# A residual MLP's second projection, turned so that tokens lie on partitions

## The chip, the cores and the metric

The kernel runs on one core of a Trainium2 chip. The metric is the device time of one execution, in microseconds (us). The engines named here are TensorE (PE for its products, PEld for its weight loads), VectorE (DVE), ScalarE (ACT), GpSimd (POOL) and SyncE (SP), which issues the transfers.

## The reference, cut to what matters

One transformer layer over 8 sequences of 1024 tokens with 128 features. The first half is causal linear attention followed by an MLP of width 512, the second half a mixture of 16 experts. Each half has its own shift, scale and gate per sequence, made from a conditioning vector.

```python
h = _layernorm(x) * (1 + ca) + sa
x = x + ga * attn_ref(h)          # inside: h1 = h + attention; h1 + f2(gelu(f1(norm(h1)))) + f2_b
h = _layernorm(x) * (1 + cb) + sb
x = x + gb * ffn_ref(h)           # mixture of experts, top 4 of 16, plus a shared expert
```

The change is about the term `ga * (f2(gelu(...)) + f2_b)`, where `ga` is one row of 128 numbers per sequence, clamped away from zero.

## The kernel before, in words

The work goes in 8 steps. A step takes 512 tokens of each of two sequences (`q` = 0, 1), as four tiles of 128 tokens. Four stages run beside each other in the loop `iteration(c, s, p, m)`: `c` is the step whose experts are computed, `s` the one whose attention and MLP run, `p` the one whose queries and keys are made, `m` the one whose first norm is taken. Nine iterations cover the 8 steps: in the first there is no `c`, in the seventh and eighth no `m` (called steps 6 and 7 here, counting `s` from 0). Steps 1 to 5 have all four stages and are called the middle steps.

An iteration is 20 slots `n`. Slots 1 to 17 each carry one expert unit: two up projections (`c_up`, lines 329 to 331, three products each, since every weight and input is split into a high and a low part), silu on ACT (L768), its product with the second projection on DVE (`gu`, L1176), the routing weights spread over the tokens on PE (`c_comb`, L529), their product on DVE (`hid`, L1185), and the down projection two slots later (`c_down`, L540). Slot 8 is the shared expert: its up projection goes to the bank `psC` and waits until `hid` of slot 7 has read that bank; its silu is L770 and its product L1172. Slot 6 (`MLP_SLOT`) also holds the MLP: `a_f1` and `a_f2` in turn on PE, gelu on ACT (L731).

Before, the second projection keeps features on partitions: `f2` is the stationary operand, 512 tokens of `gf` stream by (L467). ACT then copies the sum with the gate as scale and the gated bias (`a_y2`, L739), PE transposes that copy back into `psR` (`a_y2T`, L472, eight 128x128 transposes in slot 7), and DVE adds it to `xg` (`a_X`, L1095). `xg` is made on POOL: `a_gate_x1` (L879) multiplies the attention's residual by the gate, `a_mix` (L885) adds the input rows `xb`. The statistics of `X` (`a_stats3`, L958) and its norm follow.

The order is written out by hand and is fixed on every engine. On DVE slot 6 begins with the first norm of step `m`: statistics (L958), their aggregate (L963), `m_u` (L989); in every second middle step the clamp of gate rows (L1198 to L1204); then the first half of `m_h` (L1002), which waits for `rstd` and `hb` from POOL, and only then `gu` of slot 6. On POOL slot 6 is `inv_std` (L859 to L865) on that aggregate, two `hb` (L875), and four `xg` operations.

Of the kernel before, what the change touches and what calls it, by code (L numbers as in the profile page):

```python
# [50 lines left out]
def layer_kernel(nc, a):  # L51
# [4 lines left out]
    with ExitStack() as ctx:  # L56
# [27 lines left out]
        gaf2b = sb("gaf2b", [P, NSEQ])  # L84
# [99 lines left out]
        def qk_bank(p, q):  # L184
# [21 lines left out]
            state_ready u2_ready u2b_ready u2T_ps u2hi u2lo x1_gated xg_ready f1_ps gelu_done f2_ps y2_ready  # L206
            y2T_ps X_ready Xo_ready u3_ready u3b_ready u3T_ps h2_ready h2hi h2lo gate_ps tanh_done route parts_ready
# [5 lines left out]
         state_ready, u2_ready, u2b_ready, u2T_ps, u2hi, u2lo, x1_gated, xg_ready, f1_ps, gelu_done, f2_ps, y2_ready,  # L213
         y2T_ps, X_ready, Xo_ready, u3_ready, u3b_ready, u3T_ps, h2_ready, h2hi, h2lo, gate_ps, tanh_done, route, parts_ready,
# [31 lines left out]
        def wide(row, n=TILES):  # L246
# [79 lines left out]
        def _(pe):  # L326
# [240 lines left out]
            def iteration(c, s, p, m):  # L567
                for n in range(2 * ALLU + 2):
                    mlp = n == MLP_SLOT and s is not None
                    shared = unit(c, n)[1] == UNITS  # L570
                    if mlp:
                        if c is None:
                            pe.wait_ge(s_weights, 3)
                            pe.wait_ge(moe_in, 16 * len(MOE))
# [275 lines left out]
        def _(pool):  # L850
# [56 lines left out]
            split_lo(1)  # L907

            def iteration(c, s, p, m):
                for n in range(2 * ALLU + 2):  # L910
# [7 lines left out]
                    if s is not None and n == MLP_SLOT:  # L918
# [29 lines left out]
        def _(dve):  # L948
# [310 lines left out]
            gates, gate_signs = modc[:, GA:GB + 1:GB - GA, :], rank[:, 0:2 * NSEQ].rearrange("p (j b) -> p j b", j=2)  # L1259
            sign_of(gates, gate_signs)  # L1260
            chain(clamp(gates, gate_signs))
            dve.tensor_scalar(gaf2b[:, :], modc[:, GA, :], vecs[:, F2B:F2B + 1], None, ALU.mult)
# [173 lines left out]
```

## Time and profile before

| | |
|---|---|
| time, median of 3 runs (lowest to highest) | 681.45 us (679.61 to 683.44) |
| the profiled execution: its time, its span | 683.17 us, 681.4 us |
| TensorE products busy, share of the span | 644.9 us, 95% |
| DVE busy | 518.4 us, 76% |
| ACT busy | 299.7 us, 44% |
| POOL busy | 159.9 us, 23% |
| mean granted TensorE clock | 0.958 of full |

The span is the time from the first to the last instruction. Busy TensorE time holds the time that products take to run through, so that 95% is not an engine at its peak. Rows of a timeline are read as start, duration, engine, line, operation, what it writes and reads, how many like it were merged; a bracket at the end is the idle time before it and what ended it. Starts of products that queue behind a longer one are the moment of issue, which can lie a little ahead of the moment at which the array is free.

### The profile page before, as it was taken

To read this page: it belongs to the slowest core of one execution; us is meant where nothing else is said; L and a number is where in the kernel's file an instruction comes from. 1 tells how busy PE (TensorE), PEld (TensorE's weight loads), DVE (VectorE), ACT (ScalarE), POOL (GpSimd) and SP (SyncE) were. 2 spreads that over 40 slices of the span, in tenths; PEclk is the share of its full clock that TensorE was granted. 3 is DMA by queue.
4 is the path that set the end of the run, shared out by engine and by line. 5 is a ranking of instruction groups with operands and counts; after the bars stand their busy time and mean duration, and the time that the engine had idled before them with its cause. 6 is when DMAs were issued, how large, how long until landed. Compare 5 with 4: busy or idle time off the path is not lost.

```text
span 681.4 us, 8796 instructions
## 1 busy us (share of the span) xinstructions
PE 644.9 (95%) x2808; PEld 424.4 (62%) x2808; DVE 518.4 (76%) x1644; ACT 299.7 (44%) x508; POOL 159.9 (23%) x202
## 2 busy tenths in 40 slices
PE   6668799999999999999999999999989997999997
PEld 4444566666666766666666767666656665667664
DVE  7889867988778877988779887988764877267554
ACT  4605635543465345543464344543455433442321
POOL 2445221521143021520143021520150203110000
PEclk9759779999999999999999999999989999899999
DMA  7210300000300030000300030000200011000100
GB/s 240 62 31 1 94 1 0 1 8 9 109 0 1 15 108 2 0 3 15 109 1 0 17 100 10 1 0 16 78 0 0 16 42 37 1 0 16 46 6 27
DMA packets 29647, 20.89 MB, mean 31 GB/s; under 512 B 2144, under 2 KB 27680, under 8 KB 29600
## 3 DMA queue, kind: packets, MB, share of 16 engines
q1 hardware_dynamic: 29600, 20.33, 9.6%
q8 instruction: 22, 0.36, 0.2%
q14 instruction: 25, 0.20, 0.1%
HBM read 11.93 MB, written 4.19 MB: 24 GB/s over the span
## 4 chain that ended last, share of the span: by engine, by line
PE 79%; DVE 10%; ACT 5%; issue 2%; POOL 1%; ACTq 0%; DVEq 0%; POOLq 0%
PE psCY L540 17%; PE psAB L329 11%; PE psAB L331 9%; PE psAB L330 9%; PE psR L467 7%; PE psCY L529 5%; PE psR L429 3%; PE psR L434 2%; PE psR L483 2%; PE psP L408 2%; PE psR L425 2%; PE psR L358 2%; DVE un L969 1%; PE psR L490 1%; PE psP L372 1%
## 5 line engine op out<-in xcount | busy, mean ns | idle before, releaser
L768 ACT ACTIVATE g<-psAB 128x512 f32<-128x512 f32 x128 | 76.4, 597 | 172.7 <-PE psAB L331 171.6
L540 PE MATMUL psCY<-hid,w 128*128 128x512 f32 (+1 forms) x288 | 148.9, 605 | 0.1
L1176 DVE TENSOR_TENSOR gu<-psAB,g 128x512 f32<-128x512 f32 x128 | 87.9, 687 | 71.3 <-ACT g L768 39.8
L329 PE MATMUL psAB<-h_h,w_h 128*128 128x512 f32 x256 | 131.3, 513 | 0.0
L331 PE MATMUL psAB<-h_l,w_h 128*128 128x512 f32 x256 | 102.1, 399 | 0.0
L330 PE MATMUL psAB<-h_h,w_l 128*128 128x512 f32 x256 | 101.7, 397 | 0.0
L1185 DVE TENSOR_TENSOR hid<-psCY,gu 128x512 f32<-128x512 f32 x128 | 88.0, 687 | 10.1 <-PE psCY L529 8.0
L329 PEld LDWEIGHTS psAB<-h_h,w_h 128*128 128x128 f32 x256 | 48.8, 190 | 31.6 <-issue 19.5
L467 PE MATMUL psR<-gf,f 128*128 128x512 f32 x128 | 64.0, 591 | 0.0
L731 ACT ACTIVATE gf<-psAB,f1bias 128x512 f32<-128x512 f32 x64 | 43.1, 686 | 42.6 <-PE psAB L331 30.7
L330 PEld LDWEIGHTS psAB<-h_h,w_l 128*128 128x128 f32 x256 | 49.0, 191 | 20.3 <-issue 14.1
L540 PEld LDWEIGHTS psCY<-hid,w 128*128 128x128 f32 (+1 forms) x288 | 51.4, 190 | 16.1 <-issue 8.6
L529 PE MATMUL psCY<-combT,sel 128*128 128x512 f32 x128 | 56.0, 437 | 0.8 <-ACT combT L759 0.4
L331 PEld LDWEIGHTS psAB<-h_l,w_h 128*128 128x128 f32 x256 | 48.7, 190 | 11.5
L889 POOL TENSOR_TENSOR h_l<-h2T,h_h 128x512 fp32r<-128x512 f32 x16 | 20.6, 1286 | 125.0 <-ACT h_h L750 125.0
L1002 DVE SCALAR_TENSOR_TENSOR h<-u,rstd_x,modr 128x128 f32<-128x128 f32 x64 | 37.2, 644 | 5.7 <-issue 5.6
L329 PE MATMUL psAB<-u2T_h,f_h 128*128 128x512 f32 x48 | 35.8, 747 | 2.7 <-ACT gf L731 2.1
L529 PEld LDWEIGHTS psCY<-combT,sel 128*128 128x128 f32 x128 | 24.3, 190 | 18.2 <-ACT combT L759 6.1
L859 POOL TENSOR_TENSOR ve_x<-mv_x,eps 128x8 f32<-128x8 f32 x16 | 3.4, 210 | 136.9 <-DVE mv_x L963 136.9
L358 PE MATMUL psR<-ident,un 128*128 128x128 f32 x128 | 19.0, 295 | 14.4 <-DVE un L969 14.1
L467 PEld LDWEIGHTS psR<-gf,f 128*128 128x128 f32 x128 | 24.0, 188 | 8.6 <-issue 3.6
L664 ACT ACTIVATE u<-h,shift_h,rstd_h 128x128 f32<-128x128 f32 x52 | 21.4, 485 | 16.8 <-POOL shift_h L865 16.8
(227 smaller groups left out, 1101.2 us busy)
## 6 DMA issues: line engine op xcount, KB each, us to landing
xa<-in_x SPq DMA_DIRECT2D x16, 256.0 KB, 4.1
xb<-in_x SPq DMA_DIRECT2D x16, 256.0 KB, 4.4
Xo<-X SPq DMA_DIRECT2D x8, 512.0 KB, 3.2
out<-o SPq DMA_DIRECT2D x16, 256.0 KB, 2.3
X<-in_w1T SPq DMA_DIRECT2D x1, 512.0 KB, 4.7
Xo<-in_w3T SPq DMA_DIRECT2D x1, 512.0 KB, 5.5
w<-in_w2T SPq DMA_DIRECT2D x1, 512.0 KB, 6.3
y<-in_sel SPq DMA_DIRECT2D x1, 512.0 KB, 5.3
```

The source lines that it names most:

```text
L329: pe.matmul(out, w_h, x_h, start=start, stop=False)
L330: pe.matmul(out, w_l, x_h, start=False, stop=False)
L331: return pe.matmul(out, w_h, x_l, start=False, stop=stop)
L358: last = pe.transpose(bank[:, t * P:(t + 1) * P], src[:, t, :], ident[:, :])
L467: pe.matmul(psR[:, q, :], f2[:, j, :], gf[:, i % GF, :], start=(j == 0), stop=(j == FC - 1)).then_inc(f2_ps, 1)
L529: pe.matmul(psC[:, :], sel[:, uu, :], combT[:, q, :], start=True, stop=True).then_inc(comb_ps, 1)
L540: pe.matmul(psY[:, :], w2[rows, uu, :], hid[rows, n % 3, :], start=(n % ALLU == 0), stop=(n % ALLU == ALLU - 1)).then_inc(w2_ps, 1)
L731: act.activation(gf[:, i % GF, :], (psA, psB)[i % 2][:, :], ACT.Gelu, bias=f1bias[:, i % FC:i % FC + 1]).then_inc(gelu_done, 1)
L768: act.activation(g[:, n % 2, :], psA[:, :], ACT.Silu).then_inc(silu_done, 1)
L1002: last = dve.scalar_tensor_tensor(out=h[:, q, t, :], in0=u[:, q, t, :], scalar=rstd["x"][:, k:k + 1], in1=modr[:, ROW_SA, seq(m, q), :], o ...
L1176: dve.tensor_tensor(gu[:, n % 2, :], psB[:, :], g[:, n % 2, :], ALU.mult).then_inc(gu_ready, 1)
L1185: dve.tensor_tensor(hid[:, n % 3, :], psC[:, :], gu[:, n % 2, :], ALU.mult).then_inc(hid_ready, 1)
```

## The change

The operands of the second projection change places: each 128x128 tile of `gf` is now the stationary operand, and the weights stream by, so that the result has tokens on partitions, as `X` needs it. The gate is multiplied into the weights beforehand on POOL (`a_f2g`: `f2g` for each sequence, made once in two steps, and `gf2b`, the gated bias row). The bias row is added to the input rows `xb` on DVE (`a_xb`, two additions at the head of slot 6), and POOL's `a_mix` waits for that instead of the load. The copy on ACT and the transposes on PE are gone; `a_X` waits for the projection itself, and its first half with its statistics moves from slot 7 to the end of slot 6. A broadcast load of the bias row joins the loads at the start, the gate's clamp on columns goes, and `m_h` also waits for `u1_ready`.

```diff
--- before.py
+++ after.py
...
+        f2g = sb("f2g", [P, 2, 2, FC, P])
+        f2b_row = sb("f2b_row", [P, D])
+        gf2b = sb("gf2b", [P, 2, 2, D])
...
@@ tensor engine
             def a_f2(s, i):
                 q, j = i // FC, i % FC
                 pe.wait_ge(gelu_done, 2 * FC * s + i + 1)
-                pe.matmul(psR[:, q, :], f2[:, j, :], gf[:, i % GF, :], start=(j == 0), stop=(j == FC - 1)).then_inc(f2_ps, 1)
-
-            def a_y2T(s, q):
-                pe.wait_ge(y2_ready, 2 * s + q + 1)
+                if j == 0:
+                    pe.wait_ge(f2g_ready, 2 * (s // 2) + q + 1)
                 for t in range(TILES):
-                    last = pe.transpose(psR[:, q, t * P:(t + 1) * P], y2[:, q, t * P:(t + 1) * P], ident[:, :])
-                last.then_inc(y2T_ps, 1)
+                    cols = slice(t * P, (t + 1) * P)
+                    last = pe.matmul(psR[:, q, cols], gf[:, i % GF, cols], f2g[:, s // 2 % 2, q, j, :],
+                                     start=(j == 0 and t == 0), stop=(j == FC - 1 and t == TILES - 1))
+                last.then_inc(f2_ps, 1)
...
@@ scalar engine
-            def a_y2(s, q):
-                act.wait_ge(f2_ps, 2 * FC * s + FC * q + FC)
...
-                act.activation(y2[:, q, :], psR[:, q, :], ACT.Identity, scale=modc[:, GA, bass.ds(b, 1)],
-                               bias=gaf2b[:, bass.ds(b, 1)]).then_inc(y2_ready, 1)
...
-                            if i == (6 if c is not None else 5):
-                                a_y2(s, 0)
                         if c is not None:
                             c_silu(c, n)
-                        a_y2(s, 1)
...
@@ gpsimd
+            def a_f2g(s, q):
+
+                rows = modr[:, ROW_GA, seq(s, q), :]
+                pool.wait_ge(s_modr, NSEQ // 2 + 1 + s // 2)
+                if s:
+                    pool.wait_ge(f2_ps, 2 * FC * (s - 2))
+                pool.tensor_tensor(f2g[:, s // 2 % 2, q, :, :], f2[:, :, :], wide(rows, FC), ALU.mult).then_inc(f2g_ready, 1)
+                pool.tensor_tensor(gf2b[:, s // 2 % 2, q, :], f2b_row[:, :], rows, ALU.mult).then_inc(gf2b_ready, 1)
+
             def a_mix(s, q):
 
                 pool.wait_ge(x1_gated, 2 * s + q + 1)
-                pool.wait_ge(xb_in[q], 16 * s + 16)
+                pool.wait_ge(xb_ready, 2 * s + q + 1)
...
+            pool.wait_ge(moe_in, 16 * len(MOE))
+            for q in range(2):
+                a_f2g(0, q)
...
+                    if s and s % 2 == 0 and n in (2, 3):
+                        a_f2g(s, n - 2)
...
@@ vector engine
+            def a_xb(s, q):
+                dve.wait_ge(xb_in[q], 16 * s + 16)
+                dve.wait_ge(gf2b_ready, 2 * (s // 2) + q + 1)
+                dve.tensor_tensor(xb[:, q, :, :], xb[:, q, :, :], wide(gf2b[:, s // 2 % 2, q, :]), ALU.add).then_inc(xb_ready, 1)
+
             def a_X(s, q):
-                dve.wait_ge(y2T_ps, 2 * s + q + 1)
+                dve.wait_ge(f2_ps, 2 * FC * s + FC * q + FC)
                 dve.wait_ge(xg_ready, 2 * s + q + 1)
...
                     if n == MLP_SLOT and s is not None:
+                        a_xb(s, 0)
+                        a_xb(s, 1)
...
-                    if s is not None and n == 7:
+                    if s is not None and n == MLP_SLOT:
                         a_X(s, 0)
                         a_stats3(s, 0)
+                    if s is not None and n == 7:
                         if c is None:
                             m_h(m, 0)
                         a_X(s, 1)
```

DVE, a middle step without gate rows, the head of slot 6, before (`u2T_l` closes slot 5, `st_x` and `mv_x` are the statistics of step `m`, `u` is `m_u`):

```order
L1086 TENSOR_TENSOR u2T_l<-psR,u2T_h 128x512 [waits u2hi]
L958 BN_STATS st_x<-xa 128x6 [waits xa_in0]
L958 BN_STATS st_x<-xa 128x6 x3
L958 BN_STATS st_x<-xa 128x6 [waits xa_in1]
L958 BN_STATS st_x<-xa 128x6 x3
L963 BN_AGGR mv_x<-st_x 128x2 [waits stats_x]
L963 BN_AGGR mv_x<-st_x 128x2 x7
```

The same place now:

```order
L1084 TENSOR_TENSOR u2T_l<-psR,u2T_h 128x512 [waits u2hi]
L1089 TENSOR_TENSOR xb<-xb,gf2b 128x512 [waits gf2b_ready,xb_in0]
L1089 TENSOR_TENSOR xb<-xb,gf2b 128x512 [waits gf2b_ready,xb_in1]
L955 BN_STATS st_x<-xa 128x6 [waits xa_in0]
L955 BN_STATS st_x<-xa 128x6 x3
L955 BN_STATS st_x<-xa 128x6 [waits xa_in1]
L955 BN_STATS st_x<-xa 128x6 x3
L960 BN_AGGR mv_x<-st_x 128x2 [waits stats_x]
```

The two additions stand ahead of the statistics and of all that follows in slot 6.

DVE, the same step, from `gu` of slot 6 to the second half of `X`, before:

```order
L1176 TENSOR_TENSOR gu<-psAB,g 128x512 [waits w3_ps,silu_done]
L1185 TENSOR_TENSOR hid<-psCY,gu 128x512 [waits comb_ps,gu_ready]
L1002 SCALAR_TENSOR_TENSOR h<-u,rstd_x,modr 128x128 [waits u_ready,hb_ready,rstd_x]
L1002 SCALAR_TENSOR_TENSOR h<-u,rstd_x,modr 128x128 x3
L1176 TENSOR_TENSOR gu<-psAB,g 128x512 [waits w3_ps,silu_done]
L1185 TENSOR_TENSOR hid<-psCY,gu 128x512 [waits comb_ps,gu_ready]
L1095 TENSOR_TENSOR X<-psR,xg 128x512 [waits Xo_ready,xg_ready,y2T_ps]
L958 BN_STATS st_X<-X 128x6 [waits X_ready]
L958 BN_STATS st_X<-X 128x6 x3
L1095 TENSOR_TENSOR X<-psR,xg 128x512 [waits xg_ready,y2T_ps]
```

The same place now:

```order
L1179 TENSOR_TENSOR gu<-psAB,g 128x512 [waits w3_ps,silu_done]
L1188 TENSOR_TENSOR hid<-psCY,gu 128x512 [waits comb_ps,gu_ready]
L1000 SCALAR_TENSOR_TENSOR h<-u,rstd_x,modr 128x128 [waits u1_ready,u_ready,hb_ready,rstd_x]
L1000 SCALAR_TENSOR_TENSOR h<-u,rstd_x,modr 128x128 x3
L1098 TENSOR_TENSOR X<-psR,xg 128x512 [waits Xo_ready,xg_ready,f2_ps]
L955 BN_STATS st_X<-X 128x6 [waits X_ready]
L955 BN_STATS st_X<-X 128x6 x3
L1179 TENSOR_TENSOR gu<-psAB,g 128x512 [waits w3_ps,silu_done]
L1188 TENSOR_TENSOR hid<-psCY,gu 128x512 [waits comb_ps,gu_ready]
L1098 TENSOR_TENSOR X<-psR,xg 128x512 [waits xg_ready,f2_ps]
```

The first half of `X` and its statistics now stand ahead of `gu` and `hid` of slot 7 instead of behind them.

PE, the end of slot 6 and slot 7 of a middle step, before (`psR<-gf,f` is the second projection, `psR<-ident,y` the transposes):

```order
L467 MATMUL psR<-gf,f 128x512 [waits gelu_done] x2
L329 MATMUL psAB<-h_h,w_h 128x512 [waits silu_done]
L330 MATMUL psAB<-h_h,w_l 128x512
L331 MATMUL psAB<-h_l,w_h 128x512
L329 MATMUL psAB<-h_h,w_h 128x512 [waits gu_ready]
L330 MATMUL psAB<-h_h,w_l 128x512
L331 MATMUL psAB<-h_l,w_h 128x512
L472 MATMUL psR<-ident,y 128x128 [waits y2_ready]
L472 MATMUL psR<-ident,y 128x128 x3
L472 MATMUL psR<-ident,y 128x128 [waits y2_ready]
L472 MATMUL psR<-ident,y 128x128 x3
L529 MATMUL psCY<-combT,sel 128x512 [waits hid_ready]
```

The same place now:

```order
L473 MATMUL psR<-f2g,gf 128x128 [waits gelu_done]
L473 MATMUL psR<-f2g,gf 128x128 x3
L473 MATMUL psR<-f2g,gf 128x128 [waits gelu_done]
L473 MATMUL psR<-f2g,gf 128x128 x3
L331 MATMUL psAB<-h_h,w_h 128x512 [waits silu_done]
L332 MATMUL psAB<-h_h,w_l 128x512
L333 MATMUL psAB<-h_l,w_h 128x512
L331 MATMUL psAB<-h_h,w_h 128x512 [waits gu_ready]
L332 MATMUL psAB<-h_h,w_l 128x512
L333 MATMUL psAB<-h_l,w_h 128x512
L531 MATMUL psCY<-combT,sel 128x512 [waits hid_ready]
```

Eight products of 128 columns stand where two of 512 stood, and the eight transposes are gone. In both, TensorE runs a product of this type as two products and two weight loads.

## Rows read from the trace of the kernel before

**Rows 1.** The page's part 1: busy time of each engine, share, instructions.
```profile
PE 644.9 (95%) x2808; PEld 424.4 (62%) x2808; DVE 518.4 (76%) x1644; ACT 299.7 (44%) x508; POOL 159.9 (23%) x202
```

**Rows 2.** Timeline of DVE, step 4: start, us, line, operation, count, idle before.
```profile
356.57 5.30 DVE L1002 SCALAR_TENSOR_TENSOR h<-u,rstd_x,modr 128x128 f32<-128x128 f32 x4 [2.82 <-issue]
361.80 0.68 DVE L1176 TENSOR_TENSOR gu<-psAB,g 128x512 f32<-128x512 f32 x1
...
363.12 1.13 DVE L1002 SCALAR_TENSOR_TENSOR h<-u,rstd_x,modr 128x128 f32<-128x128 f32 x4
364.17 0.68 DVE L1176 TENSOR_TENSOR gu<-psAB,g 128x512 f32<-128x512 f32 x1
365.11 0.69 DVE L1185 TENSOR_TENSOR hid<-psCY,gu 128x512 f32<-128x512 f32 x1 [0.26 <-PE psCY L529]
365.72 0.68 DVE L1095 TENSOR_TENSOR X<-psR,xg 128x512 f32<-128x512 f32 x1
366.44 0.87 DVE L958 BATCH_NORM_STATS2 st_X<-X 128x6 f32<-128x128 f32 x4
```

**Rows 3.** Timeline of POOL, step 4.
```profile
351.56 0.20 POOL L859 TENSOR_TENSOR ve_x<-mv_x,eps 128x8 f32<-128x8 f32 x1 [8.90 <-DVE mv_x L963]
...
356.44 1.27 POOL L879 TENSOR_TENSOR xg<-x,modr 128x512 f32<-128x512 f32 x1
...
360.46 1.27 POOL L885 TENSOR_TENSOR xg<-xg,xb 128x512 f32<-128x512 f32 x1
```

**Rows 4.** Timeline of PE, step 4: the shared expert, then the next spread.
```profile
366.79 0.39 PE L330 MATMUL psCY<-h_h,w_l 128*128 128x512 f32 x1
...
368.82 0.50 PE L529 MATMUL psCY<-combT,sel 128*128 128x512 f32 x1
```

**Rows 5.** The chain that ended last, step 4: start, us, what.
```profile
356.75 0.86 PE psR L467 x2
...
363.90 0.88 PE psR L472 x8
```

**Rows 6.** Timeline of PE, step 5: products with 128x128 tiles as weights.
```profile
416.94 1.95 PE L372 MATMUL psP<-wv,u1T 128*128 128x128 f32 x16
418.64 0.48 PE L329 MATMUL psAB<-h_h,w_h 128*128 128x512 f32 x1
418.96 0.39 PE L330 MATMUL psAB<-h_h,w_l 128*128 128x512 f32 x1
419.19 0.39 PE L331 MATMUL psAB<-h_l,w_h 128*128 128x512 f32 x1
```

**Rows 7.** The one addition of DVE with both operands in SBUF, 128x512: ns.
```profile
L1284 DVE TENSOR_TENSOR f_l<-g,f_h x1: 674/674/674, 41.6 to 41.6; 128x512 fp32r<-128x512 f32 x1
```

**Rows 8.** Timeline of step 1, DVE, then PE: the same places.
```profile
133.77 0.68 DVE L1176 TENSOR_TENSOR gu<-psAB,g 128x512 f32<-128x512 f32 x1
...
135.99 0.39 PE L330 MATMUL psCY<-h_h,w_l 128*128 128x512 f32 x1
...
138.23 0.50 PE L529 MATMUL psCY<-combT,sel 128*128 128x512 f32 x1 [0.22 <-DVE hid L1172]
```

**Rows 9.** Timeline of steps 6 and 7, DVE and POOL: the second norm.
```profile
496.57 5.05 DVE L969 TENSOR_SCALAR un<-x,mv_x,rstd_x 128x128 f32<-128x128 f32 x4
...
500.27 1.26 POOL L885 TENSOR_TENSOR xg<-xg,xb 128x512 f32<-128x512 f32 x1
...
575.79 3.15 DVE L969 TENSOR_SCALAR un<-x,mv_x,rstd_x 128x128 f32<-128x128 f32 x4 [0.77 <-POOL rstd_x L862]
```

**Rows 10.** Timeline of step 0: PE's wait for gelu, DVE's second `X`.
```profile
61.92 0.50 PE L329 MATMUL psAB<-u2T_h,f_h 128*128 128x512 f32 x1 [1.63 <-ACT gf L731]
...
69.02 0.69 DVE L1095 TENSOR_TENSOR X<-psR,xg 128x512 f32<-128x512 f32 x1 [0.60 <-PE psR L472]
```

**Rows 11.** Step 6: PE's wait for the second norm; busy times and PEclk behind it.
```profile
501.67 1.97 PE L358 MATMUL psR<-ident,un 128*128 128x128 f32 x8 [2.40 <-DVE un L969]
...
501.60:505.20 3.60, 3.53 (x11) 2.63 (x12) 2.96 (x6) 1.05 (x1) 2.43 (x2) 0.55 0.00 0
```

More of the change, by code:

```diff
@@ L83, in layer_kernel @@
         modc = sb("modc", [P, 4, NSEQ])
-        gaf2b = sb("gaf2b", [P, NSEQ])
         bqk = sb("bqk", [P, 1])
@@ L205, in layer_kernel @@
             kT_ready v_ps v_ready kt_ps kt_ready sc_ps sc_ready num_ps den_ready rden_ready x1_ready state_sum
-            state_ready u2_ready u2b_ready u2T_ps u2hi u2lo x1_gated xg_ready f1_ps gelu_done f2_ps y2_ready
-            y2T_ps X_ready Xo_ready u3_ready u3b_ready u3T_ps h2_ready h2hi h2lo gate_ps tanh_done route parts_ready
+            state_ready u2_ready u2b_ready u2T_ps u2hi u2lo x1_gated xg_ready f1_ps gelu_done f2_ps f2g_ready gf2b_ready xb_ready
+            X_ready Xo_ready u3_ready u3b_ready u3T_ps h2_ready h2hi h2lo gate_ps tanh_done route parts_ready
             parts_ps combT_ready w1_ps w3_ps comb_ps silu_done gu_ready hid_ready w2_ps y_ready
@@ L212, in layer_kernel @@
          kT_ready, v_ps, v_ready, kt_ps, kt_ready, sc_ps, sc_ready, num_ps, den_ready, rden_ready, x1_ready, state_sum,
-         state_ready, u2_ready, u2b_ready, u2T_ps, u2hi, u2lo, x1_gated, xg_ready, f1_ps, gelu_done, f2_ps, y2_ready,
-         y2T_ps, X_ready, Xo_ready, u3_ready, u3b_ready, u3T_ps, h2_ready, h2hi, h2lo, gate_ps, tanh_done, route, parts_ready,
+         state_ready, u2_ready, u2b_ready, u2T_ps, u2hi, u2lo, x1_gated, xg_ready, f1_ps, gelu_done, f2_ps, f2g_ready, gf2b_ready, xb_ready,
+         X_ready, Xo_ready, u3_ready, u3b_ready, u3T_ps, h2_ready, h2hi, h2lo, gate_ps, tanh_done, route, parts_ready,
          parts_ps, combT_ready, w1_ps, w3_ps, comb_ps, silu_done, gu_ready, hid_ready, w2_ps, y_ready,
@@ L267, in layer_kernel @@
                 (causal[:, :], "causal"), (carry[:, :], "carry"), (raw_f1[:, 0, :], "f1_wT"),
-                (ob_row[:, :], "o_b_row"), (gb_row[:, :], "gate_b_row")]
+                (ob_row[:, :], "o_b_row"), (f2b_row[:, :], "f2_b_row"), (gb_row[:, :], "gate_b_row")]
         MOE = [(flat(raw_w1), "w1T"), (flat(raw_w3), "w3T"), (w2[:, 0:UNITS, :].rearrange("p a b -> p (a b)"), "w2T"),
@@ L586, in iteration @@
                                 a_f2(s, i - 2)
-                            if c is None and i == 2 * FC - 1:
-                                a_y2T(s, 0)
                     if s is not None and n == 18:
@@ L605, in iteration @@
                     if s is not None and n == 7:
-                        if c is not None:
-                            a_y2T(s, 0)
-                        else:
+                        if c is None:
                             p_transpose(p, 0)
-                        a_y2T(s, 1)
-                        if c is None:
                             p_transpose(p, 1)
@@ L732, in a_gelu @@
                                bias=f1bias[:, i % FC:i % FC + 1]).then_inc(gelu_done, 1)
-            def a_y2(s, q):
-                act.wait_ge(f2_ps, 2 * FC * s + FC * q + FC)
-                if s == 0:
-                    act.wait_ge(s_weights, 3)
-                b = seq(s, q)
-                act.activation(y2[:, q, :], psR[:, q, :], ACT.Identity, scale=modc[:, GA, bass.ds(b, 1)],
-                               bias=gaf2b[:, bass.ds(b, 1)]).then_inc(y2_ready, 1)
             def a_h2(s, q):
@@ L923, in iteration @@
                             pool.wait_ge(s_wlo, len(SPLITS))
-                        if s % 2 == 0:
-                            pool.wait_ge(s_modr, NSEQ // 2 + 1 + s // 2)
                         a_gate_x1(s, 0)
@@ L998, in m_h @@
                     dve.wait_ge(hb_ready, 2 * m)
+                    dve.wait_ge(u1_ready, 2 * m)
                 dve.wait_ge(u_ready, 2 * m + q if m else 1)
@@ L1258, in _ @@
             chain(dve.tensor_scalar(modc[:, CB, :], modc[:, CB, :], 1.0, None, ALU.add))
[L1259 to L1262, printed above, removed]
+            sign_of(modc[:, GB, :], rank[:, 0:NSEQ])
+            chain(clamp(modc[:, GB, :], rank[:, 0:NSEQ]))
             for k in (1, 0):
@@ L1414 @@
         "f1_wT": get("attn_f1_w").T, "f2_wT": chunks(get("attn_f2_w").T),
-        "o_b": get("attn_o_b"), "gate_b": get("ffn_gate_bias"), "gate_wT": get("ffn_gate_w").T,
+        "o_b": get("attn_o_b"), "f2_b": get("attn_f2_b"), "gate_b": get("ffn_gate_bias"), "gate_wT": get("ffn_gate_w").T,
         "w1T": get("ffn_w1").reshape(E * F, D).T, "w3T": get("ffn_w3").reshape(E * F, D).T,
@@ L1430 @@
     a["o_b_row"] = a["o_b"].partition_broadcast(P)
+    a["f2_b_row"] = a["f2_b"].partition_broadcast(P)
     a["gate_b_row"] = a["gate_b"].partition_broadcast(P)
```

## The prediction, made before the changed kernel ran

> **What bounds the kernel now.** I read the page's busy times first: TensorE 95%, DVE 76%, POOL 23% [rows 1]. That looks like a kernel in which only TensorE's work counts. But DVE's share is a mean over slots, and the edit falls on slots 6 and 7, so I read the timelines of one middle step there, DVE beside POOL and TensorE. The reader is to see three things.
>
> First, the head of slot 6 is one chain through two engines. POOL stands idle 8.90 us until DVE has aggregated step m's statistics (351.56), then makes rstd, `hb` and four `xg` operations, the last ending at 360.46 + 1.27 = 361.73 [rows 3]. Second, DVE's first half of `m_h` is four tiles that take 1.13 us when alone (363.12) and 5.30 us here: it runs beside the four `xg`, from 356.57 to 361.87, and ends as they end [rows 2, 3]. So DVE gets one tile done for each POOL operation, and `gu` of slot 6 starts at 361.80 because POOL is done. Third, what hangs on it: `gu` of slot 7 starts at 364.17, and `hid` of slot 7 ends at 365.11 + 0.69 = 365.80 [rows 2]. The shared expert's first product needs that. Its second starts at 366.79 [rows 4], and products of this kind follow at 0.23 (418.96 to 419.19 [rows 6]), so the first ran from 366.56. DVE is 0.76 us ahead of TensorE there, and no more.
>
> **TensorE's own work, per step.** Removed: 8 chunks of the second projection, each two products of 512 columns, 0.86 us [rows 5], together 6.88; and the eight transposes with the gap behind them, 0.88 [rows 5]. Added: 32 products with 128x128 tiles of `gf` as weights, run as 64. The trace has this kind of product: 16 of them, each with its own weights, start at 416.94 and the next product at 418.64, 0.106 each, and what follows starts its second product 0.32 later instead of 0.23, a gap of 0.09 [rows 6]. That is 64 x 0.106 = 6.80, and 7 such gaps (the last two chunks adjoin), 0.63. Net 6.80 + 0.63 - 6.88 - 0.88 = -0.33 us a step. Bounds: -0.96 without gaps, +0.3 with gaps twice as long.
>
> The Trainium skill (page "TensorE: Matmul & The Clock Gate", section "Part 3: Packing small matmuls — row/col tiling") says that a weight load overlaps a running product only where their row groups differ; all these use all 128 rows, so by that rule loads and products would take turns. The rows differ from it: 0.106 a product is a quarter of the 0.43 that 512 columns take, so columns alone fill the time. The rule's result is among the rivals.
>
> ACT loses two copies a step; it is busy 44% and not waited for there, so I count nothing.
>
> **The DVE chain, middle steps 1 to 5.** Two edits add to it. (a) `a_xb`: two additions with both operands in SBUF, 128x512. One such takes 0.674 [rows 7]; two, slightly overlapped, 1.30. They stand ahead of the statistics, so POOL's whole chain, and with it the end of `m_h` and `gu` of slot 6, comes 1.30 later: 363.10 instead of 361.80. POOL itself is idle while they run. DVE's 2.82 us of waiting at 356.57 [rows 2] is no cover: it waits there for POOL, which moves along. (b) `X`'s first half with its statistics (0.72 to the next start, then 0.87, less overlap: 1.50 [rows 2]) now precedes `gu` of slot 7. So that starts at 364.17 + 1.30 + 1.50 = 366.97; `gu` and `hid` take 0.68 + 0.04 + 0.69, and `hid` ends at 368.38. With 0.1 for the wake-up the shared product starts at 368.5 instead of 366.56. The spread of slot 9, which waits for the shared `hid`, follows the shared product by 368.82 - 366.56 = 2.26 [rows 4], so it comes at 370.75 instead of 368.82: +1.95. The transposes' 0.88 is already in this: TensorE comes earlier and waits longer.
>
> In step 1 (likewise 3 and 5) gate rows lengthen slot 6. There `gu` of slot 7 stands at 133.77 [rows 8], now 136.57; `hid` ends at 137.98, the shared product starts at 138.1, the spread at 140.35 instead of 138.23 [rows 8]: +2.1. Behind it TensorE is filled again, and the later chains (norm of `X`, routing, next scores) start from these engines' own progress, so I let the whole delay stand. Sum: 3 x 2.1 + 2 x 1.95 = +10.2. Bounds: +2.5 if only half of it lands (rival two), +15 with the clock (rival three).
>
> **Steps 6 and 7.** There is no step m, and POOL runs `hb` and `xg` right behind the second norm's rstd, beside that norm on DVE: its four tiles take 5.05 us and 3.15 [rows 9], where four tiles of that size take 1.13 alone [rows 2]. TensorE waits 2.40 for them in step 6 [rows 11]. Now `a_mix` waits for `a_xb`, which DVE reaches only behind the norm: POOL stops ahead of 500.27 [rows 9], where the fourth tile still had a 1.26 us operation beside it. That saves 1.1 in step 6; in step 7 one of the two operations met goes, 0.8. `X` ahead of `gu` costs nothing here, since DVE idles through slot 6. With TensorE's 2 x -0.33: -2.6. Bounds: -0.7 if the norm gains nothing; -4.8 if the clock no longer drops (below).
>
> **Start and step 0.** POOL's `f2g` at the start runs beside DVE's attention chain; a DVE copy next to it can lose one POOL operation, 0 to 1.27 [rows 3]; I take 0.6. The extra 64 KB load I count at nothing: it comes with a dozen others, ahead of a chain through DVE, and at worst pushes it 0.2. In step 0 the second `X` loses its wait for the transposes (0.60 of idle [rows 10]), but POOL's mixes now stand behind `a_xb` and then beside `m_h`, which can cost 2.5; I take +0.5, bounds -0.9 and +2.5. For steps 2, 4 and 6 POOL makes new weights in slots 2 and 3, inside its idle time: nothing.
>
> **Sum.** +10.2 - 2.6 + 0.6 + 0.5 = +8.7 us. The profiled execution took 683.17 (span 681.4 and 1.8 around it), 1.7 above the median of 681.45; a difference carries over, so 681.45 + 8.7 = 690 us.
>
> **Rivals.**
> 1. Faster: TensorE's work is the bound throughout. For it: 95% busy [rows 1], and nothing else is as full. Then all eight steps gain 0.33, steps 6 and 7 another 1.9, step 0 0.9, and a clock that no longer drops some 2: 681.45 - 7.4 = 674. It holds if `hid` of slot 7 ends before TensorE is through the down projections ahead of the shared product, at about 366.5 in step 4's times; I have it at 368.38. Against it: 0.76 us of lead and 2.8 us of added DVE time. Chance 0.09.
> 2. Half: one of (a) and (b) is absorbed, for example since DVE's tiles slip between POOL's operations earlier. Then `hid` ends about 367.1, the delay is 0.7 a middle step, and the sum is 3.5 - 2.6 + 1.1 = +2, 683.5 to 685. Chance 0.13.
> 3. Slower still: the wait lowers the clock. After 2.40 us of waiting in step 6 the granted clock averaged 0.55 over 3.6 us (the windows row: its length, busy times of PE, PEld, DVE, ACT, POOL, then PEclk), so mostly the 1.2 GHz level, and eight transposes took 1.97 us [rows 11]; after 1.63 us in step 0 products ran at full pace, 0.50 [rows 10]. The new wait is about 1.9 to 2.3, in between. If each of five drops costs 1.1 (1.97 against 0.88), the time is 696; up to 1.7 each, 699. Chance 0.22.
> 4. Loads and products take turns: 64 pairs at twice 0.106, +6.8 a step, +54: about 740. Rows 6 are the case itself. By the skill's rule above this would be the outcome. Chance 0.02.
>
> **How the numbers follow.** Forecast 690, its own range 686 to 694, chance 0.54. A difference of 0.5% (3.4 us, 678.0 to 684.9) is about what a measurement of this kernel can tell from none. Faster by more: rival 1, 0.09. Same: half of rival 2 and 0.04 of a sum in which step 0 and steps 6 and 7 come out at their lower bounds, 0.10. Slower: the rest, 0.81. The range reaches from rival 2 to the upper end of rival 3: 683 to 698.
>
> **What would show it.** Right: in steps 1 to 5 TensorE waits about 2 us at the shared expert, released by DVE's `hid`; POOL's idle time ahead of `ve_x` grows by 1.3; DVE's `gu` of slot 7 comes 2.8 us later behind the start of slot 6; the second norm of step 6 takes near 4 us; the new products are 0.106 us apart. Wrong: no wait at the shared expert (rival 1), a wait near 0.7 (rival 2), PEclk well under 1 behind that wait (rival 3), or products 0.21 apart (rival 4).

## The result, and the profile of the changed kernel

The changed kernel took 690.72 us (median of 4 runs, 688.93 to 691.45) beside 682.45 us for the kernel before in the same session: 8.3 us more, ratio 1.0119 with a 95% interval of 1.0089 to 1.0149. The profiled execution took 688.93 us with a span of 687.1.

The busy times of the changed kernel (those of before are [rows 1]) say little: TensorE less, DVE and POOL more.

```profile
PE 637.5 (93%) x3128; PEld 447.9 (65%) x3128; DVE 526.1 (77%) x1659; ACT 288.8 (42%) x492; POOL 174.8 (25%) x218
```

To see where the time went I need a marker that every step has in both traces: the first product, of three, in the third group of the first MLP projection, in slot 6. From TensorE's timeline of the kernel before, the marker in steps 1, 5, 6 and 7:

```profile
118.60 0.50 PE L329 MATMUL psAB<-u2T_h,f_h 128*128 128x512 f32 x1 [0.15 <-ACT gf L731]
...
426.37 0.51 PE L329 MATMUL psAB<-u2T_h,f_h 128*128 128x512 f32 x1
...
507.09 0.55 PE L329 MATMUL psAB<-u2T_h,f_h 128*128 128x512 f32 x1
...
584.52 0.55 PE L329 MATMUL psAB<-u2T_h,f_h 128*128 128x512 f32 x1
```

The same four in the changed kernel:

```profile
121.36 0.50 PE L331 MATMUL psAB<-u2T_h,f_h 128*128 128x512 f32 x1 [0.16 <-ACT gf L727]
...
436.87 0.50 PE L331 MATMUL psAB<-u2T_h,f_h 128*128 128x512 f32 x1 [0.16 <-ACT gf L727]
...
517.06 0.54 PE L331 MATMUL psAB<-u2T_h,f_h 128*128 128x512 f32 x1
...
591.13 0.54 PE L331 MATMUL psAB<-u2T_h,f_h 128*128 128x512 f32 x1
```

Start and step 0 lost 2.76 us (121.36 - 118.60). Four middle steps took 315.51 instead of 307.77, 1.94 more each. From step 5's marker to the end of the span it is 250.23 instead of 255.03; one middle step's 1.94 is in that, so steps 6 and 7 gave back 6.7. Together 2.8 + 5 x 1.94 - 6.7 = 5.7, the difference of the two spans. The medians differ by 8.3: the profiled execution of before lay 0.7 above its median then, that of the changed kernel 1.8 below. Where those 2.5 us lie no trace shows; the mean granted clock is one candidate, since it was 0.968 in the profiled execution of the changed kernel and 0.960 to 0.964 in its other three.

Why a middle step is longer stands in step 4. DVE from `m_h` on (start, duration, engine, line, operation), to hold against [rows 2]:

```profile
366.47 5.32 DVE L1000 SCALAR_TENSOR_TENSOR h<-u,rstd_x,modr 128x128 f32<-128x128 f32 x4 [2.83 <-issue]
371.71 0.68 DVE L1179 TENSOR_TENSOR gu<-psAB,g 128x512 f32<-128x512 f32 x1
372.42 0.69 DVE L1188 TENSOR_TENSOR hid<-psCY,gu 128x512 f32<-128x512 f32 x1
373.03 1.13 DVE L1000 SCALAR_TENSOR_TENSOR h<-u,rstd_x,modr 128x128 f32<-128x128 f32 x4
374.08 0.68 DVE L1098 TENSOR_TENSOR X<-psR,xg 128x512 f32<-128x512 f32 x1
374.80 0.87 DVE L955 BATCH_NORM_STATS2 st_X<-X 128x6 f32<-128x128 f32 x4
375.58 0.67 DVE L1179 TENSOR_TENSOR gu<-psAB,g 128x512 f32<-128x512 f32 x1
376.29 0.69 DVE L1188 TENSOR_TENSOR hid<-psCY,gu 128x512 f32<-128x512 f32 x1
```

POOL's wait for the statistics in the same step, beside [rows 3]:

```profile
361.45 0.20 POOL L844 TENSOR_TENSOR ve_x<-mv_x,eps 128x8 f32<-128x8 f32 x1 [10.10 <-DVE mv_x L960]
```

TensorE there, beside [rows 4]; the first three lines are one chunk of the new products and what follows it:

```profile
359.09 1.05 PE L473 MATMUL psR<-f2g,gf 128*128 128x128 f32 x8
359.89 0.48 PE L331 MATMUL psAB<-u2T_h,f_h 128*128 128x512 f32 x1
360.21 0.39 PE L332 MATMUL psAB<-u2T_h,f_l 128*128 128x512 f32 x1
...
377.04 0.50 PE L331 MATMUL psCY<-h_h,w_h 128*128 128x512 f32 x1 [1.65 <-DVE hid L1188]
...
379.41 0.50 PE L531 MATMUL psCY<-combT,sel 128*128 128x512 f32 x1
```

`gu` of slot 7 stands 375.58 - 358.28 = 17.30 us behind the marker of its step (before 364.17 - 349.57 = 14.60): 2.70 later. POOL idles 1.20 longer. TensorE, which no longer has the transposes to do, first stands a little for `gu` of slot 6 and then 1.65 us for `hid` of slot 7. The waits of TensorE over the middle steps (us in total, times, longest) count it:

```profile
PE psCY L331 <- DVE hid L1188: 8.3, 5, 1.7
PE psAB L331 <- DVE gu L1179: 2.8, 5, 0.8
```

Both together are 2.2 us a step: 1.7 for `hid` in each of the five, and for `gu` 0.8 in steps 1, 3 and 5 and 0.2 in steps 2 and 4. Behind the wait of step 4 the granted clock is 1.00 (PEclk is the number ahead of the last two), and the same in the other four middle steps:

```profile
377.00:381.00 4.00, 3.95 (x14) 2.63 (x15) 2.85 (x9) 1.19 (x2) 0.00 (x0) 1.00 0.01 4
```

### The profile page after: what moved, and what is told of

Same layout as the page of the kernel before. It is cut to its first block, busy times and chain, and to the rows that moved or that the text cites. A ratio compares the mean times of both kernels' runs of the same rounds, so it can differ in the third digit from the quotient of the medians.

```text
span 687.1 us, 9501 instructions
## 1 busy us (share of the span) xinstructions
PE 637.5 (93%) x3128; PEld 447.9 (65%) x3128; DVE 526.1 (77%) x1659; ACT 288.8 (42%) x492; POOL 174.8 (25%) x218
## 4 chain that ended last, share of the span: by engine, by line
PE 70%; DVE 19%; issue 4%; ACT 2%; POOL 1%; DVEq 0%; ACTq 0%; POOLq 0%
PE psCY L542 16%; PE psAB L331 9%; PE psAB L332 8%; PE psAB L333 8%; PE psCY L531 5%; DVE h L1000 4%; PE psR L473 3%; PE psR L431 3%; PE psR L485 2%; PE psR L360 2%; PE psR L436 2%; DVE st_x L955 2%; PE psP L410 2%; PE psR L427 2%; PE psP L374 1%
## 5 line engine op out<-in xcount | busy, mean ns | idle before, releaser
L542 PE MATMUL psCY<-hid,w 128*128 128x512 f32 (+1 forms) x288 | 147.3, 599 | 0.1
L331 PE MATMUL psAB<-h_h,w_h 128*128 128x512 f32 x256 | 126.8, 495 | 2.8 <-DVE gu L1179 2.8
L473 PEld LDWEIGHTS psR<-f2g,gf 128*128 128x128 f32 x512 | 67.4, 196 | 5.1
L473 PE MATMUL psR<-f2g,gf 128*128 128x128 f32 x512 | 67.6, 279 | 0.0
L1000 DVE SCALAR_TENSOR_TENSOR h<-u,rstd_x,modr 128x128 f32<-128x128 f32 x64 | 38.9, 670 | 8.0 <-issue 5.7
L331 PE MATMUL psAB<-u2T_h,f_h 128*128 128x512 f32 x48 | 24.0, 499 | 5.7 <-ACT gf L727 5.7
```

Source lines behind the costliest of these rows:

```text
L331: pe.matmul(out, w_h, x_h, start=start, stop=False)
L473: last = pe.matmul(psR[:, q, cols], gf[:, i % GF, cols], f2g[:, s // 2 % 2, q, j, :], start=(j == 0 and t == 0), stop=(j == FC - 1 and t = ...
L542: pe.matmul(psY[:, :], w2[rows, uu, :], hid[rows, n % 3, :], start=(n % ALLU == 0), stop=(n % ALLU == ALLU - 1)).then_inc(w2_ps, 1)
L1000: last = dve.scalar_tensor_tensor(out=h[:, q, t, :], in0=u[:, q, t, :], scalar=rstd["x"][:, k:k + 1], in1=modr[:, ROW_SA, seq(m, q), :], o ...
```

## The experiments

The theory was the prediction's: DVE's queue in slots 6 and 7, with (a) the two additions ahead of the statistics and (b) `X` ahead of `gu`, makes the shared expert late. Rival A: TensorE's own new products cost the time. Rivals B and C: only (b), or only (a), counts. All times stand beside runs of the kernel before on the same chip (682.3 to 682.7), and kernels of different sessions are compared by their ratios to it.

**The additions on POOL** (undoes (a) in steps 1 to 5).

```diff
 # POOL, slot 3, steps 1 to 5
+    a_xb_pool(s, 0); a_xb_pool(s, 1)   # the same waits and addition, as pool.tensor_tensor
 # DVE, head of slot 6
-    a_xb(s, 0); a_xb(s, 1)
+    if c is None or m is None:
+        a_xb(s, 0); a_xb(s, 1)
```

> The two additions of gf2b to xb run on POOL in slot 3 of steps 1 to 5 instead of on DVE at the head of slot 6; X's first half stays ahead of gu of slot 7. My theory (DVE's queue in slots 6 and 7 delays the shared expert, 1.30 us by the additions and 1.50 by X): the wait at the shared expert shrinks from 1.65 us to about 0.35, TensorE's period of a middle step goes from about 1.9 us over the kernel before to about 0.65 over it, 5 x 1.3 = 6.5 us less than the changed kernel: 684 us. Rival A (TensorE's own new products cost the time): no change, 690 to 691. Rival B (only X ahead of gu counts): 690 to 691 as well, with the wait unchanged at 1.65. Rival C (only the additions count): about 680.5.

685.51 us, ratio 1.005 (1.0034 to 1.0066). The four-step stretch is 310.63 us, 0.72 a step over before: 1.22 saved a step. The wait for `hid` shrank to 0.98 in step 4, 6.6 over the five, not to the 0.35 that I had written. In step 4 `hid` of slot 7 did come 1.22 us earlier behind the marker, but TensorE, which no longer stood for `gu` of slot 6, reached the product 0.56 earlier too.

**`X` behind `hid` of slot 7** (undoes (b) in steps 1 to 5).

```diff
-    if s is not None and n == MLP_SLOT:
+    if s is not None and n == (7 if c is not None and m is not None else MLP_SLOT):
         a_X(s, 0); a_stats3(s, 0)
```

> X's first half and its statistics go back behind hid of slot 7 in steps 1 to 5; the additions to xb stay on DVE at the head of slot 6. My theory: gu of slot 7 comes 1.50 us earlier, the wait at the shared expert shrinks from 1.65 to about 0.15, a middle step is about 0.45 us over the kernel before: 5 x 1.5 = 7.5 less than the changed kernel, 683 us; up to 685 if the statistics of X, now 1.3 later than in the kernel before, make the third transposes late. Rival A (TensorE's products): 690 to 691. Rival B (only X ahead of gu counts): 680.5. Rival C (only the additions count): 690 to 691.

685.95 us, ratio 1.0066 (1.0041 to 1.0091); 311.24 us, 0.87 a step over before: 1.07 saved, not 1.50. The waits of TensorE say why: the one for `hid` of slot 7 is nearly gone, but the next spread now waits for the shared expert's own `hid` (L1175), which on DVE stands behind both halves of `X`.

```profile
PE psAB L331 <- DVE gu L1179: 2.8, 5, 0.8
PE psCY L531 <- DVE hid L1175: 2.3, 5, 0.5
...
PE psCY L331 <- DVE hid L1188: 0.8, 5, 0.2
```

**Both.**

> Both of the last two edits in steps 1 to 5: additions on POOL in slot 3, X's first half behind hid of slot 7. TensorE's products are those of the changed kernel. My theory: no wait at the shared expert is left, the middle steps are 0.3 us each under the kernel before, 5 x 2.25 = 11.3 less than the changed kernel: 679 to 680 us. Rival A (TensorE's products cost the time): 690 to 691. Rivals B and C: about 680 too, so this run decides between my theory and rival A alone.

678.28 us, ratio 0.9941 (0.9922 to 0.9959): faster than before with the same new products, so rival A falls, and since each edit alone saved about half, B and C fall too. The waits for `hid` of slot 7 and for `gu` are out of the list:

```profile
PE psCY L531 <- DVE hid L1183: 2.1, 5, 0.5
PE psR L492 <- DVE parts L1173: 2.0, 1, 2.0
PE psAB L331 <- ACT gf L727: 0.8, 5, 0.2
```

Four steps take 306.75 us, 0.26 a step under before; from the changed kernel's 1.94 that is 2.19, and the two edits alone gave 1.22 and 1.07. They add.

**The cost of the additions doubled** (changed kernel; two more additions of the same size on DVE into a buffer nobody reads).

```diff
     a_xb(s, 0); a_xb(s, 1)
+    if c is not None and m is not None:     # steps 1 to 5
+        ...                                 # two waits
+        for q in range(2):
+            dve.tensor_tensor(y2[:, q, :].rearrange(...), x1[:, q, :, :], wide(gf2b[...]), ALU.add)
```

> The changed kernel with two more DVE additions of the same size (x1 and gf2b into an unused buffer) behind the two to xb in steps 1 to 5: the suspected cost doubled. The added results are not used. My theory: gu of slots 6 and 7 and so the shared expert's product come 1.3 us later still, its wait grows from 1.65 to about 2.95 us in each of five steps: 6.5 us more than the changed kernel, 697. If the granted clock then falls behind the longer wait (as it does in step 6 of the kernel before behind 2.40 us), 1.5 to 2 us more in each step: 705 to 707. Rival A (TensorE's products cost the time, the wait is slack): 691.

694.23 us, ratio 1.0184 (1.0146 to 1.0222). The four steps take 320.24 us, 3.12 each over before: 1.18 more than the changed kernel, as the additions' 1.20 say. In total it is 4.4 by the ratios and not 6.5, with start and step 0 a microsecond shorter in this execution. TensorE's waits did not become one long one. In step 4 it stands 1.43 us for `gu` of slot 6 and then again 1.65 for `hid` (step 2 is alike), and the granted clock behind either was 1.00. In steps 1, 3 and 5 it stands 2.0 us for `gu`, and there the clock fell: 0.59, 0.63 and 0.67 over the next 4 us. Step 1, timeline and window:

```profile
136.27 0.50 PE L331 MATMUL psAB<-h_h,w_h 128*128 128x512 f32 x1 [2.00 <-DVE gu L1179]
...
137.59 3.29 PE L542 MATMUL psCY<-hid,w 128*128 128x512 f32 x4
140.86 0.50 PE L331 MATMUL psCY<-h_h,w_h 128*128 128x512 f32 x1
```

```profile
136.27:140.27 4.00, 4.00 (x8) 2.00 (x8) 3.93 (x12) 0.00 (x0) 0.00 (x0) 0.59 0.00 0
```

The slower clock cost nothing there. The four down projections took 3.29 us, 1.88 in step 4 of the changed kernel, but TensorE no longer waited for `hid` behind them, so the way from step 1's marker to step 2's still grew by 1.17 only. DVE set the pace, and TensorE's slower work went into time in which it would have stood.

**Steps 6 and 7 alone** (kernel before; POOL's first mix waits for DVE's half of the second norm).

```diff
     pool.wait_ge(x1_gated, 2 * s + q + 1)
+    if s >= STEPS - 2:
+        pool.wait_ge(u2_ready, s + 1)
```

> The kernel before with one wait more: in steps 6 and 7 POOL's first mix stands until DVE's second norm is through its first half, as the changed kernel makes it do by the way. Tests the term of steps 6 and 7 apart from all else. My theory as forecast: the norm of step 6 falls from 5.05 us to about 3.9 and that of step 7 from 3.15 to about 2, 1.1 + 0.8 us less: 680.5. If also the clock no longer drops behind the shorter waits (as the trace of the changed kernel suggests, 3.90 us from the transposes to the next products instead of 5.4 to 5.5): 3 us more, 677.5. Rival: the gain in steps 6 and 7 comes from TensorE's new products and not from the norm: 682 to 683, no change.

680.77 us, ratio 0.9967 (0.9947 to 0.9987). The norms take 3.96 and 2.06 us instead of 5.05 and 3.15 [rows 9]. Step 6's marker comes 2.70 us nearer to that of step 5, and step 7's 1.04 nearer to step 6's. TensorE's timeline of step 6 in this run, and in a fence of its own the windows behind the waits of steps 6 and 7, to hold against [rows 11]:

```profile
501.68 1.09 PE L358 MATMUL psR<-ident,un 128*128 128x128 f32 x8 [1.31 <-DVE un L971]
```

```profile
501.60:505.20 3.60, 3.52 (x17) 2.64 (x18) 3.38 (x7) 2.51 (x4) 3.37 (x3) 1.00 0.00 0
576.40:581.90 5.50, 5.46 (x18) 3.55 (x18) 3.85 (x6) 1.97 (x4) 3.79 (x3) 0.69 0.00 0
```

The wait shrinks by 1.09, and the products behind it run at the 2.4 GHz level: the marker follows the transposes by 3.89 us instead of 5.42 (507.09 - 501.67). In step 7 the wait shrinks by as much, but the clock falls all the same: 0.69.

**The additions on POOL in steps 6 and 7 too** (on top of both edits; POOL no longer waits for DVE there).

```diff
-    if c is not None and m is not None and n == 3:
+    if c is not None and s is not None and n == 3:
         a_xb_pool(s, 0); a_xb_pool(s, 1)
```

> As the run with both edits, with the additions on POOL in slot 3 in steps 6 and 7 too (step 0 stays on DVE). Then POOL no longer waits for DVE's second norm ahead of its mixes there. Tests steps 6 and 7 from the other side. My theory: the norms are 5.05 and 3.15 us again, TensorE waits about 2.4 and 3.4 us and its granted clock falls behind; 3 to 5 us more than with both edits, 681.5 to 683. Rival (the steps' gain is TensorE's products and the additions' move off a queue): 678 or less.

683.95 us, ratio 1.0009 (0.9991 to 1.0028): 4.6 more than with both edits by the ratios. The profiled execution, 681.01, is one of the shortest of twelve; from step 1's marker to the end it is 3.7 us longer than that with both edits. In it step 6 waits 2.42 us again and its clock falls, and step 7 waits 3.43 but its clock does not fall (timeline of step 6, then the windows behind both waits):

```profile
502.47 1.97 PE L360 MATMUL psR<-ident,un 128*128 128x128 f32 x8 [2.42 <-DVE un L974]
```

```profile
502.40:506.00 3.60, 3.53 (x11) 2.53 (x12) 2.96 (x6) 1.04 (x1) 2.44 (x2) 0.53 0.00 0
579.20:583.10 3.90, 3.81 (x18) 2.64 (x18) 3.68 (x7) 0.93 (x3) 2.47 (x2) 1.00 0.00 0
```

**Step 0** (on top of both edits; its two additions on POOL too, ahead of the loop).

```diff
 # POOL, before the loop, behind a_f2g(0, q)
+    for q in range(2):
+        a_xb_pool(0, q)
 ...                        # DVE leaves the two out in step 0
```

> As the run with both edits (additions on POOL in slot 3, X's first half behind hid of slot 7, steps 1 to 5), and step 0's two additions run on POOL too, ahead of the loop, right behind the first gated weights. Tests the term of step 0. My theory: in step 0 POOL's first mix waits 2.80 us for DVE's additions, so that all its four operations fall beside m_h, whose eight tiles take 5.33 us instead of 3.70; without it m_h starts 1.3 earlier and ends 2.5 to 2.9 earlier, and the step from 0 to 1 gives back that: 675.5 to 676. Against it: POOL's two additions (2.6 us) fall beside the DVE copies that prepare the first MLP weights, up to 1 us lost: 676.5. Rival: what step 0 lost is the cost of the gated weights at the start, and the wait is hidden: no change, 678.

676.16 us, ratio 0.9903 (0.9879 to 0.9926): 2.6 less than with both edits by the ratios. In the run with both edits, which has the additions on DVE in step 0, the eight tiles of `m_h` on DVE and TensorE's long wait for gelu were:

```profile
53.13 1.28 DVE L1097 TENSOR_TENSOR xb<-xb,gf2b 128x512 f32<-128x512 f32 x2
54.33 5.33 DVE L1008 SCALAR_TENSOR_TENSOR h<-u,rstd_x,modr 128x128 f32<-128x128 f32 x8
...
65.83 0.80 PE L331 MATMUL psAB<-u2T_h,f_h 128*128 128x512 f32 x1 [4.63 <-ACT gf L727]
```

With them on POOL:

```profile
53.11 3.71 DVE L1010 SCALAR_TENSOR_TENSOR h<-u,rstd_x,modr 128x128 f32<-128x128 f32 x8
...
62.99 0.50 PE L331 MATMUL psAB<-u2T_h,f_h 128*128 128x512 f32 x1 [2.06 <-ACT gf L727]
```

The granted clock over the 4 us behind that wait was 0.50 there and is still only 0.57 here.

**The second half of `X` late** (on top of that; `a_X(s, 1)` in slot 8 behind the shared `hid`).

> As the run with step 0's additions on POOL, and in steps 1 to 5 the second half of X goes behind the shared expert's hid as well (slot 8). In the run with both edits the spread of slot 9 still waits 0.4 us for that hid, which stands behind X's second half. My theory: those 0.4 us go in each of five steps, 2 us less than the run with step 0's additions on POOL, if the third transposes still find X's norm in time; about 674. Rival: statistics of X 0.7 us later make the third transposes late, and nothing is won.

676.21 us, ratio 0.9908 (0.9884 to 0.9933): nothing won. In the list of waits the 0.4 us a step for the shared `hid` fell apart into 0.2 for it and 0.2 for the next `gu`, and the middle steps stood 0.06 us under before instead of 0.28. That the third transposes would be late, my rival, is not in the list; what took the rest is open.

**Start** (on top of that; POOL's order ahead of the loop).

```diff
     split_lo(0)
-    inv_std("x", 1)
-    split_lo(1)
     ...                        # a_f2g(0, q), a_xb_pool(0, q)
+    inv_std("x", 1)
+    split_lo(1)
```

> As the run before it, with POOL's order at the start changed: gated weights and step 0's additions ahead of the second rstd of x and of the split of w3. Tests the start term: DVE's three operations that prepare the first MLP weights take 0.49, 0.41 and 0.67 us alone and 2.04, 1.37 and 1.63 us beside a POOL operation. My theory: two of the three meet a POOL operation in either order, so within 1 us of the run before it; 674. Rival: the start takes no part, equal to 0.2 us.

673.80 us, ratio 0.9878 (0.9855 to 0.99): 2.0 less, more than either side had said. DVE's three operations that prepare the first MLP weights took 2.04, 1.37 and 1.64 us in the run before and 0.67, 0.41 and 1.92 here: two of them now run at or near the pace that they have alone. Not all of the 2.0 need be the order's: in this execution step 0's wait for gelu was 1.72 us with the clock at 1.00 behind it, while the run before and the next run, which has this order too, waited 2.00 and had 0.57.

**The parts that helped, together**, and the same **with POOL behind the whole norm in steps 6 and 7**.

```diff
+    if m is None:                              # ahead of p_hb and of a_gate_x1
+        pool.wait_ge(u2_ready, s + 1)
```

> The additions to xb on POOL in step 0 (at the start) and in steps 1 to 5 (slot 3), on DVE in steps 6 and 7; X's first half behind hid of slot 7 in steps 1 to 5, its second half in its place there; POOL's order at the start with the gated weights first. It is the run with the changed start order without the late second half of X, which cost 0.24 us in each middle step (-0.06 against -0.28 to the kernel before). My theory: 5 x 0.24 = 1.2 us less than that run's 673.8: 672.6. Rival: the difference of 0.24 is not of that edit: 673.8.

> As the run before it, and in steps 6 and 7 POOL waits for the first half of the second norm ahead of hb and of the first xg too, not only ahead of the mix. Tests whether the norm's 3.9 and 2.0 us that are left in steps 6 and 7 come from the POOL operations beside it. My theory: four tiles take 1.13 us alone, so step 6 gets back up to 2.8 us and step 7 0.9, and TensorE's waits of 1.31 and 2.33 us shrink to nearly nothing and 1.4: 2 us less (1.3 and 0.9), 670.5. Rival: the norm is slow there for another reason and nothing changes.

673.40 us, ratio 0.9874 (0.984 to 0.9908), and 672.57 us, ratio 0.9862 (0.9828 to 0.9896). They can't be told apart, nor from the run ahead of them (so whether the late second half of `X` cost 1.2 us stays open, and the 2 us forecast for POOL behind the norm did not come), but all three are 1.2 to 1.4% under the kernel before, and they use the changed kernel's products. In the second, the norm behaved as forecast, 1.11 us in both steps, and step 6 lost its wait. Step 7 kept 1.38 us, and gave the gain back, because the clock fell: its marker follows the first transpose by 6.07 us, and by 3.90 in the first of the two, which waits 2.34. Timeline and window of the second:

```profile
568.20 0.66 PE L360 MATMUL psR<-ident,un 128*128 128x128 f32 x4 [1.38 <-DVE un L980]
569.16 1.03 PE L360 MATMUL psR<-ident,un 128*128 128x128 f32 x4 [0.31 <-ACT un L660]
```

```profile
568.20:574.20 6.00, 5.69 (x18) 3.60 (x18) 5.01 (x8) 2.87 (x6) 2.50 (x2) 0.72 0.00 0
```

## Why the prediction was right, and where it was not

**The middle steps held.** (a) was put at 1.30 and measured 1.28 for the pair, 1.20 of POOL's idle time and 1.22 a step; (b) was put at 1.50 and `gu` of slot 7 came 2.70 later for both, forecast 2.80. What (b) is worth alone is less, 1.07, since `X` behind `hid` delays the shared expert's own `hid` instead: the step that undoes (b) moves part of the wait one product further. The sum, 5 x 1.94 = 9.7, stands beside the forecast 10.2. The wait named as the sign, about 2 us at the shared expert, is 1.65 with a shorter one at `gu` ahead of it. The 0.1 for the wake-up, for which no row stood, is 0.06 (`hid` ends at 376.29 + 0.69 = 376.98, the product starts at 377.04). The lower bound stands in the text once as +2.5 and once, in rival 2, as +3.5; 9.7 is far from both.

**TensorE's own work gained more than forecast.** Eight new products take 0.80 us (359.09 to 359.89), so they run 0.10 apart, and the gap behind them is the 0.09 forecast (360.21 - 359.89 is 0.32 instead of 0.23). So rival 4 falls, and with it, here, the rule that a weight load overlaps a running product only where row groups differ (the Trainium skill, page "TensorE: Matmul & The Clock Gate", section "Part 3: Packing small matmuls — row/col tiling"): by it the eight would, as an estimate from the 0.106 a product of the forecast, have taken about twice as long. But the sum came out too small. TensorE's timeline of step 4 in the run with both edits, the marker and the shared expert's second product:

```profile
353.22 0.50 PE L331 MATMUL psAB<-u2T_h,f_h 128*128 128x512 f32 x1 [0.16 <-ACT gf L727]
...
369.84 0.39 PE L332 MATMUL psCY<-h_h,w_l 128*128 128x512 f32 x1
```

That is 16.62 us, and 366.79 - 349.57 = 17.22 before: 0.60 gained, forecast 0.33, inside the bound of 0.96. The term is the chunks: one with its three MLP products takes 0.04 more than before (124.56 - 122.97 = 1.59 instead of 121.40 - 119.85 = 1.55), where the sum has 0.08. In the length of a step only 0.26 of the 0.60 is left in that run, since 0.4 us a step of waiting for the shared `hid` remains.

**Rival 1 and rival 2 fell** with the wait of 1.65 us and its removal in two halves. **Rival 3 fell** in the changed kernel, in the place it named: behind the wait at the shared expert the granted clock stayed at 1.00 in all five steps. It was not far off: behind 2.0 us of waiting the doubled run lost the clock in three steps of five. Its price was wrong there, though, since the lower clock cost nothing while DVE set the pace.

**Steps 6 and 7 were mis-sized**: forecast -2.6, bound -4.8, measured -6.7. The mechanism is the one named (POOL's mixes leave the norm alone): TensorE's waits fell by 1.09 each, to 1.31 and 2.33, with the norm of step 6 at 3.94 (forecast near 4; 1.1 and 0.8 less). But the term that I kept for the bound alone, 2.2, came in more than full: the clock no longer fell behind either wait, worth 1.5 in step 6 (the marker 3.90 us behind the transposes instead of 5.42) and 1.6 in step 7. For step 6 the experiment on the kernel before ties it to the shorter wait. For step 7 it doesn't: the same shorter wait there left the clock at 0.69, and why it did not fall in this execution stays open. The remaining 1.4 fits TensorE's own work at twice the 0.60 above, put at 0.7; no run takes it apart.

**Start and step 0 were mis-sized the other way**: forecast +1.1, measured +2.8 in the profiled pair. In that pair the start came out 0.6 shorter instead of 0.6 longer (TensorE's first MLP product at 49.58 and at 50.22 before): POOL's new weights did cost the copy (0.82 instead of 0.41 us) and the subtraction (1.63 instead of 0.67 [rows 7]), but in this execution the multiplication ahead of them missed POOL (0.49 us instead of 2.04 before). That puts step 0 at +3.4, beyond the bound of 2.5. Some of it is chance, as more traces show. Six have the changed kernel's start and step 0, and their marker of step 1 lies at 120.36 to 122.94, 121.6 in the mean; the two with before's code up to there have 118.60 and 119.88. So in the mean the two terms cost 2.4: the start 0.6, as forecast, and step 0 1.8.

The step that failed is "I take +0.5" for step 0, which measured 3.4 in the pair and 1.8 in the mean. The bound had the mechanism, the mixes beside `m_h`, and the experiment gives 2.6 back by the ratios; what it left out is the clock behind the longer wait. In the changed kernel:

```profile
64.09 0.79 PE L331 MATMUL psAB<-u2T_h,f_h 128*128 128x512 f32 x1 [4.50 <-ACT gf L727]
```

```profile
64.83:68.83 4.00, 4.00 (x16) 3.52 (x15) 3.26 (x11) 2.07 (x5) 2.71 (x5) 0.50 0.02 6
```

The wait is 4.50 us, where 1.63 stood before [rows 10], and the products behind it ran at the 1.2 GHz level. The kernel before can lose the clock there too: in the other trace with its step 0 the wait was 2.34 us and the clock behind it 0.57, with the marker of step 1 at 119.88 instead of 118.60. How much of the 1.8 is the clock stays open.

So the total, 690 beside 690.72, owes part of its closeness to two terms that missed in opposite directions, by 4.1 and 1.7 us; that part is luck. The rest of the agreement is between medians, and the pair of traces shows only 5.7 of their 8.3, where the forecast was 8.7.

## What to carry to other kernels

When an in-order engine feeds another one just in time, a few small operations ahead of its due work cost most of their length on the other engine (here 1.2 of 1.3 us and 1.1 of 1.5), even if that one is 95% busy; look for the queue that idles ahead of that point (here POOL, 10 us) and put them there. The same products gave +1.2% with their side operations in one place and -1.3% in another. Whoever forecasts that a wait grows or shrinks should price the clock behind it too, and ask what follows it: in step 6 that term, 1.5 us, was larger than the 1.1 of the wait itself, and in the doubled run it was nothing, since another wait took it up.

## What the runs showed of the hardware

**DVE beside POOL.** Four tiles of `un` take 5.05, 3.96 and 1.11 us beside four, three and no POOL operations of 1.27, and four of `h` take 5.32 beside four `xg` of 1.27 to 1.35 and 1.13 alone: a tile gets through for each POOL operation. The Trainium skill has a pair of ports that DVE and GpSimd share under an exclusive lock, and says of DVE's two-port modes that whoever issues first keeps it for the whole instruction and the other is blocked (page "SBUF — State Buffer", section "Who interferes with whom"); the trace agrees, in that a tile beside POOL takes about as long as POOL's operation. The same holds at the start, as the prediction had allowed for: a copy takes 0.41 us before and 1.37 in the run with both edits, where POOL's gated weights stand beside it.

**The granted clock behind a wait doesn't go by the wait's length alone.** Step 6: 0.55 behind 2.40 us [rows 11], 0.53 behind 2.42, 1.00 behind 1.31. Step 0: 0.50 behind 4.50, 0.57 behind 2.06 and 2.34, 1.00 behind 1.63 and 1.72. The doubled run: 0.59 to 0.67 behind 2.0, 1.00 behind 1.43 and 1.65. In these places the longer waits go with the lower clock. Step 7 does not follow: 0.69 behind 2.33 in one kernel, 1.00 behind the same 2.33 in the changed one and behind 3.43 in another, 0.72 behind 1.38 and 0.31 in a fourth. What decides in step 7 stays open.
